# Query and key parts stored once, and copied when a stack is loaded

## What was changed

`qk_rows` now holds each of the three parts once. A chunk is stored by three transfers of 128 KB, whose destination runs over (head, row of head, 512 columns). A stack of one kind is loaded by three transfers, one for each entry of PART_RUNS, each with runs of 8 KB (four heads of 1024 columns); where an entry has copies, the source is broadcast over an outer dimension.

```diff
-STACK_IN = 16 * 2
+STACK_IN = 16 * 6
...
-        qk_rows = dram("qk_rows", [2, NB * H, DH, len(PRODUCTS), S], BF16)
+        qk_rows = dram("qk_rows", [2, NB, 3, DH, H, S], BF16)
...
-                    rows = qk_rows[kind, b * H + c * heads:b * H + (c + 1) * heads].rearrange("h d i s -> (h d) i s")
-                    for i, t, n_parts, copies in PART_RUNS[kind]:
-                        n = n_parts * copies
-                        part = parts[u][:, t:t + n_parts]
-                        sp.dma_start(rows[:, i:i + n, half * 512:(half + 1) * 512],
-                                     part if copies == 1 else part.broadcast_to([P, n, 512])
+                    for t in range(3):
+                        rows = qk_rows[kind, b, t, :, c * heads:(c + 1) * heads].rearrange("d h s -> h d s")
+                        sp.dma_start(rows[:, :, half * 512:(half + 1) * 512], parts[u][:, t]
                                      ).then_inc(parts_stored[u], 16)
...
             def load_stack(n, g):
 
+                b, head = n // NG, n % NG * HG
                 for kind in range(2):
-                    sp.dma_start(stacks[0:KROWS, g, kind],
-                                 qk_rows[kind, n * HG:(n + 1) * HG].rearrange("h d i s -> (d i) h s")
-                                 ).then_inc(stack_in[g], 16)
+                    rows = qk_rows[kind, b, :, :, head:head + HG].rearrange("t d h s -> t d (h s)")
+                    for i, t, n_parts, copies in PART_RUNS[kind]:
+                        part = rows[t:t + n_parts]
+                        if copies > 1:
+                            part = part.broadcast_to([copies, DH, HG * S])
+                        sp.dma_start(stacks[i * DH:(i + n_parts * copies) * DH, g, kind].rearrange("p h s -> p (h s)"),
+                                     part).then_inc(stack_in[g], 16)
```

## The computation

```python
Q = (x @ WQ + bQ).reshape(b, s, h, dh).transpose(0, 2, 1, 3)
K = (x @ WK + bK).reshape(b, s, h, dh).transpose(0, 2, 1, 3)
...
scores = jnp.einsum('bhqd,bhkd->bhqk', Q, K) / scale
causal = jnp.tril(jnp.ones((s, s), dtype=bool))
scores = jnp.where(causal, scores, jnp.float32(-100000.0))
A = jax.nn.softmax(scores, axis=-1)
```

## Baseline

| | |
|---|---|
| median of three runs | 1008.75 us |
| profiled execution, its own time | 1010.15 us |
| profiled execution, span of the trace | 1008.3 us |
| TensorE busy | 746.5 us (74%) |
| VectorE, ScalarE, GpSimd busy | 523.3, 360.8, 286.7 us |
| DMA moved | 216.12 MB |
| HBM read, written | 160.87, 56.37 MB |
| granted TensorE clock, mean | 0.874 |

### One profiled run, no edit

How to read it: one execution, slowest core, us unless ns; L and a number is a source line. 1 busy time by engine, 2 the same in 40 slices (tenths; PEclk the granted TensorE clock), 3 DMA queues, 4 the chain that set the end, 5 groups by cost and what they waited for, 6 DMA issues and landing times.

```text
span 1008.3 us, 13585 instructions
## 1 busy us (share of the span) xinstructions
PE 746.5 (74%) x4027; PEld 441.7 (44%) x4027; DVE 523.3 (52%) x1069; ACT 360.8 (36%) x912; POOL 286.7 (28%) x268
## 2 busy tenths in 40 slices
PE   0451222745868889888999967997679999999992
PEld 0340111331323333434445422774456777666772
DVE  6174555668778666577687750553423333333330
ACT  0122334261547635355564545211222222232220
POOL 0113544753856613100200041215311111112111
PEclk9865555766879879999999997999799999999996
DMA  8689797797853004989701032958769999999953
GB/s 264 204 286 326 259 318 260 271 300 210 242 178 133 7 31 133 305 254 340 253 1 45 1 99 87 307 184 255 207 191 304 302 291 301 296 290 299 297 151 94
DMA packets 136205, 216.12 MB, mean 214 GB/s; under 512 B 10357, under 2 KB 102058, under 8 KB 135978
## 3 DMA queue, kind: packets, MB, share of 16 engines
q1 hardware_dynamic: 114808, 150.78, 46.8%
q0 software_dynamic: 16784, 61.51, 19.5%
q10 hardware_dynamic: 4546, 3.08, 1.0%
HBM read 160.87 MB, written 56.37 MB: 215 GB/s over the span
## 4 chain that ended last, share of the span: by engine, by line
PE 47%; DVE 7%; another core or an unknown queue 3%; issue 2%; ACT 2%; DMA 1%; ACTq 0%; DVEq 0%; POOLq 0%; POOL 0%; SPq 0%
PE psum L1481 13%; PE psum L1465 12%; PE psum L1406 5%; PE psum L1420 3%; PE psum L1472 3%; PE psum L1236 3%; DVE arena L1707 3%; PE psum L1369 1%; ACT arena L1159 1%; PE psum L1249 1%; DMA arena<-qk_rows 1%; PE psum L1358 1%; PE psum L1258 1%; PE psum L1456 1%
## 5 line engine op out<-in xcount | busy, mean ns | idle before, releaser
L1159 ACT ACTIVATE arena<-psum 128x512 f32<-128x512 f32 (+3 forms) x384 | 171.6, 491 | 152.5 <-PE psum L1425 105.4
L1707 DVE TENSOR_REDUCE arena<-psum 128x2 f32<-128x1024 f32 (+2 forms) x192 | 176.2, 954 | 60.3 <-PE psum L1242 45.3
L1208 ACT ACTIVATE arena<-psum,b_cols 128x128 f32<-128x128 f32 x312 | 84.7, 382 | 267.8 <-PE psum L1472 250.4
L1481 PE MATMUL psum<-arena 128*128 128x256 f32 x624 | 146.6, 389 | 17.0 <-ACT arena L1208 17.0
L1465 PE MATMUL psum<-arena 128*128 128x512 f32 x312 | 140.7, 594 | 4.7 <-issue 4.6
L1420 PE MATMUL psum<-arena 99*128 99x512 bf16 (+3 forms) x384 | 118.9, 347 | 23.7 <-ACT arena L1159 16.1
L1481 PEld LDWEIGHTS psum<-arena 128*128 128x128 f32 x624 | 119.4, 196 | 34.2 <-issue 18.5
L1008 POOL DMA_INDIRECT results<-arena,home x39 | 61.1, 1567 | 257.7 <-DVE arena L2030 194.2
L1236 PE MATMUL psum<-arena 96*128 96x512 bf16 (+3 forms) x384 | 109.8, 352 | 32.1 <-DVE arena L1707 15.5
L2011 DVE COPY arena<-psum 128x1024 f32<-128x1024 f32 x39 | 47.8, 1225 | 106.8 <-PE psum L1465 96.9
L1406 PE MATMUL psum<-arena 128*32 128x512 f32 (+3 forms) x768 | 90.0, 543 | 0.5 <-ACT arena L1159 0.5
(11 more groups left out here) (208 smaller groups left out, 933.7 us busy)
## 6 DMA issues: line engine op xcount, KB each, us to landing
arena<-L_ffn_W SPq DMA_DIRECT2D x78, 1024.0 KB, 5.6
pairs_x<-zeros SPq DMA_DIRECT2D x4, 4160.0 KB, 25.8
arena<-qk_rows SPq DMA_DIRECT2D x16, 768.0 KB, 9.6
table<-arena SPq DMA_DIRECT2D x20, 384.0 KB
qk_rows<-arena SPq DMA_DIRECT2D x16, 384.0 KB, 5.7
arena<-pairs_x SPq DMA_DIRECT2D x39, 130.0 KB, 4.8
qk_rows<-arena SPq DMA_DIRECT2D x16, 256.0 KB, 5.9
padded<-arena SPq DMA_DIRECT2D x2, 1328.0 KB
```

The source lines that it names most:

```text
L1159: nc.scalar.activation(probs[at % 2][h][:, q0:512], banks[turn % SCORE_BANKS][:, q0:512], ACT.Exp, scale=DH ** -0.5).then_inc(exp_done, 1)
L1208: ins = nc.scalar.activation(hidden_t[:, f], banks[3 + f // 4][:, (f % 4) * P:(f % 4 + 1) * P], ACT.Relu, bias=b1_cols[:, bass.ds(e, 1), f])
L1481: ins = t_.matmul(banks[5][:, 0:D], hidden_t[:, f], w2_slot[u][:, f], start=f == 0, stop=f == FC - 1)
L1707: return v.reduce_max(part[:, 2 * pair:2 * pair + 2, qb], psum[:, first:first + 2, 0:keys], AX_X)
```

## Timing with the edit

The kernel now needs 4.6% more time.

The changed kernel takes 1057.48 us (median of ten runs, 1048.83 to 1063.35) against 1009.34 us before; the ratio is 1.046, with an interval of 1.043 to 1.050. It is slower by 4.6%. The profiled execution took 1053.88 us, with a span of 1052.1 us.

The account below looks back on a forecast made before the run. The prediction took TensorE's waits for stacks, set by the busiest of 16 DMA engines, as the bound where the change acts. Terms of +7, +6, +5 and +2 us summed to +20 us, 1029 us, range 1002 to 1052.

Parts of the forecast that it names:

- the sum: Added waits for both batches' first stacks, a small store, and issues with gathers: +20 us in total, giving 1029 us.
- 18 us (7, 6 and 5): Added waits: batch 0's first stack +7, batch 1's first stack +6, small store behind batch 1's third load +5.
- Few engines carry the stack: Stack loads: outer dimensions of 3 and 2 put some 320 KB on the first two engines, against 96 KB on each of 16.
- 13 us of data for a stack: Stack load: 320 KB per engine at 25 GB/s takes 13 us, about 15 us with overhead, against 8.88.
- predicted +7: Batch 0's first stack: its load makes the kernel wait 7 us more (4 to 11), as gathers share the engines.
- predicted +6: Batch 1's first stack: its load makes the kernel wait 6 us more.
- The stacks loaded at least a stage ahead cost nothing: Stack loads issued at least a stage before use: no added time.
- the +5 us for one of them: Batch 1: the third load, issued behind others, holds a small store that scores wait for, +5 us.
- The stores, half the bytes and no gain: Chunk stores: outer dimension becomes 8, so their engines carry as many runs as before and gain nothing despite half the bytes.
- Four more issues and slower gathers, +2 us: Stack loads and gathers: four more issues and slower gathers together add 2 us.
- The rival: Stack loads share all 16 engines: exposed loads 3 us shorter each, stores 1 us; kernel 1001 us; no separate chance given.

## Review

### Why the prediction was right in direction and wrong in size

The forecast was 1029 us with a range of 1002 to 1052, and 0.78 for slower; the kernel takes 1057.5 us. The main cause of the slowdown is that loads whose outer dimension is 3 or 2 (the broadcast over copies) are carried by few of the 16 DMA engines: giving the same loads, with the same bytes, runs and issues, an outer dimension of 16 took the ratio to the kernel before from 1.046 to 1.009. Two steps of the sum failed. It put the stacks that are loaded a stage ahead at nothing, and it reckoned with a rate for the first stack that the engines reach only at the end of the load. The waits that it forecast were 18 us (7, 6 and 5); those measured grew by 42.5 us.

- **Few engines carry the stack, about 320 KB on each of the first two: the mechanism held.** While TensorE stood waiting for a stack at 427 to 434 us, the DMA share was 0.28 to 0.34, where it had been 1.07 in the same load before the change. The Trainium skill, DMA: Bandwidth & Descriptors, section "Why a DMA increments its semaphore by 16 and not by 1", has a transfer use the largest number up to 16 that divides the slowest dimension of both sides, and the lowest-numbered engines. The runs agree on the number: with that dimension raised to 16 the cost fell by 3.7 of 4.6 points, and an order of rows with 6 on the outside made the old kernel's loads slower, by 1.9 points. The semaphore updates that the DMA engines make, 71 for the six loads of a stack and 96 with the outer dimension of 16, fit three, two and four times 16 engines. Of 48 updates of three small stores queued behind such a load, 42 came more than 11 us before the load ended, and 6, as many as two for each store, only around its end: two engines were late. Which two, no trace shows.

- **13 us of data for a stack, from 25 GB/s for an engine, and 15 us in all: mis-sized.** The direct waits grew by 11.9 us for batch 0's first stack (predicted +7) and by 11.0 us for batch 1's (predicted +6), 9.9 us more than the sum had. 25 GB/s was the best rate of all 16 engines together, and in the tail of the load, where few others work, the engines come near it: 41 packets of 8 KB in 7 us are 48 GB/s, 24 for each of two engines. But for the first 6 us (417 to 423 us) all 16 engines moved 191 and then 153 GB/s, 12 and 10 GB/s each, and a packet of 8 KB took 0.70 us at the median instead of 0.31. An estimate from these rates: each of the two engines gets 65 KB in those 6 us, and the 255 KB left take 10.6 us at 24 GB/s, until 433.6 us; the matmul that waited started at 434.73. In the kernel before, this load ran at 225 and then 279 GB/s with all engines busy, 14 and 17 GB/s each, which would have been the nearer rate for the start. Six issues instead of two also put the last one 2.9 us behind the first, where it was 0.4.

- **"The stacks loaded at least a stage ahead cost nothing": wrong, and the larger miss.** No matmul waited for those stacks, but each of SyncE's transfers lines up behind them, and the small stores of row maxima are such transfers. They were waited for four times and 24.4 us in all, where it had been once and 4.8 us: +19.6 us. The sum had only the +5 us for one of them, behind the third load of batch 1; there the wait was 7.6 us and none before the change, so this term held. The other 12.0 us had no term: a new wait of 10.1 us in batch 0 for stores behind the load of its last stack, 1.5 us more in the wait before it, and 0.5 us in batch 1. With only each batch's first stack spread over all engines, 21.8 us of these waits stayed, and so did 1.8 points of the ratio over the kernel with all loads spread. A small store landed 19.2 us after its issue at the worst, where others of the same size take 2.3 us: it is not their own time. The Trainium skill, the same page, section "Queues, rings and completion order", says that on each engine descriptors are consumed in ring order, which fits: the small stores issued from 301.85 us on found the load of batch 0's last stack ahead of them on the few engines, and landed at 322.29 us, 2.0 us after that load's last update.

- **The stores, half the bytes and no gain: as forecast.** The last store of a batch's first half landed 2.88 us after its issue against 2.77, and ScalarE waited 12.2 us for stores in all against 12.7. GpSimd waited 12.3 us for one store, against 2.7, and 1.3 with all loads spread. So stores with an outer dimension of 8 and half the bytes came no sooner. Whether they would with 16 was not tried, since the partitions' order (head, row of head) and 8 KB runs for the loads together leave 8 on the outside.

- **Four more issues and slower gathers, +2 us: the issues cost nothing shown.** Eight issues for a stack in the old kernel gave a ratio of 0.999 (0.995 to 1.003). No run took the gathers by themselves.

- **The rival, all 16 engines share the loads and long runs make them faster, 1001 us:** with the loads spread over 16 engines by the order of their rows the kernel was still 0.9% slower than before, not faster. In batch 0 issue to first matmul took 11.4 us against 11.3, in batch 1 11.2 against 9.4. Runs of 8 KB did not make this load faster than runs of 2 KB.

What stays open is the last 0.9%. It is not the number of issues by itself. In the one trace of that kernel the stores ahead of the first load landed about 5 us late, which was not so in two other traces with the same stores, and the load in batch 1 was 1.8 us longer. Stores on eight engines, the long runs, or the repeated reads of the same rows can each be behind it; no run told them apart.

### What to carry to other kernels

Before a transfer is reshaped for fewer bytes or longer runs, count what its busiest DMA engine carries: a broadcast over three or two copies as the outer dimension left the transfer to as many engines, and putting the 16 rows outside and the copies inside won back 3.7 of the 4.6 points without a byte or an issue more. A low DMA share while every compute engine waits for a transfer (0.28 to 0.34 here) was the mark of it. The rate of one engine is that of the stretch it works in: 10 to 12 GB/s here while all 16 were busy, 24 at the end. A load with slack isn't free either, if small transfers that are waited for follow it on the same queue.

### What the runs showed of the hardware

Stack loads with slack that kept two engines busy after the others were done held back stores of 8 KB, which landed up to 19.2 us after their issue, while the DMA engines as a whole were 0.30 busy from 300 to 310 us and 0.59 from 310 to 320 us. Transfers with an outer dimension of 6, 8 and 16 made 7, 9 and 16 updates of their semaphores from the DMA engines, which tells on how many engines a transfer ran.

TensorE's granted clock went to 0.50, the lower level of 1.2 GHz, while it stood idle in the wait for batch 1's first stack (427 to 434 us), and was 1.00 before that wait (417 to 423 us); in the kernel before, without a long wait there, it stayed at 1.00 from 401 to 412 us. Even so TensorE's busy time in all grew by only 1.7 us, so that the clock is a small part of the loss and the idle time nearly all of it.
